# Narrow attention quads handled in pairs after the softmax, with part of the subtraction on ScalarE

### What is the reference?

```python
def _attend(q, k, v):
    sim = jnp.einsum('bhid,bhjd->bhij', q, k) * HD ** (-0.5)
    attn = jax.nn.softmax(sim, axis=-1)
    out = jnp.einsum('bhij,bhjd->bhid', attn, v)
    return out.transpose(0, 2, 1, 3).reshape(out.shape[0], -1, D)
h1 = _modulate(_ln(x), sh_msa, sc_msa)
q, k, v = jnp.split(h1 @ W_qkv + b_qkv, 3, axis=-1)
x = x + (_attend(_heads(q), _heads(k), _heads(v)) @ W_proj + b_proj)
h2 = _modulate(_ln(x), sh_x, sc_x)                  # then cross attention
...
h3 = _modulate(_ln(x), sh_mlp, sc_mlp)
x = x + (jax.nn.gelu(h3 @ W_fc1 + b_fc1, approximate=True) @ W_fc2 + b_fc2)
```

### What was edited?

Narrow quads go in pairs from the product with v on. v8 holds each head's eight columns and its column of ones at offset 9 of a width of 41, with zeros on both sides; two windows of 32 columns place the first quad's result in columns 0 to 8 and the second quad's in columns 9 to 17 of one PSUM group, accumulated by two matmuls. The product stands after the scores and the transposes of a slot, the copy, the turning back and the division happen once per pair, and a third buffer for the exponents keeps both quads of a pair alive. In a narrow slot that does not follow certain halves of an MLP's first projection (58 of the 64), VectorE subtracts in three score banks and ScalarE in the fourth, in two pieces of 128x128; the maxima are stored negated and the subtraction is an addition. ScalarE takes the first half of the exponents, the output copies (back8), its bank, and then the second half of the exponents. A narrow attention's output projection stands one slot later, the second projection of an MLP in halves one slot later again, and the layer norm statistics behind the narrow self attentions are taken two slots after the residual.

```diff
 def attention_out_slot(i):
-    return FIRST[i] + (QUADS + 1 if is_wide(i) else QUADS + 2)
+    return FIRST[i] + (QUADS + 1 if is_wide(i) else QUADS + 3)
 def down_slot(i):
-    return up_slot(i, 1) + 1
+    return up_slot(i, 1) + (2 if in_halves(i) else 1)
+def stats_slot(i):
+    at = out_slot(i)
+    return at + 2 if not is_mlp(i) and is_narrow(i) and attention(i) % 2 == 0 and at + 2 in QUAD else at
+def pair_end(n):
+    return n in NARROW_NO and QUAD[n][1] % 2 == 1
+def shared(n):
+    return n in NARROW_NO and not any(half == 1 or not in_halves(i) for i, half in ups_at(n - 1))
+PROBS_AT = {n: QUAD_NO[n] % (3 if n in NARROW_NO else 2) for n in sorted(QUAD)}
...
-        v8 = several("v8", 2, [P, NB, H, GROUP])
+        v8 = several("v8", 2, [P, NB, H, GROUP + 9])
-        probsT = several("probsT", 2, [P, 8, P])
+        probsT = several("probsT", 2, [P, 8, P]) + [qk[2][:].rearrange("p i c -> p (i c)").rearrange("p (j n) -> p j n", n=P)]
...
+            def shift_last(n):
+                k = QUAD_NO[n]
+                act.wait_ge(top_ready, k + 1)
+                if k >= 2:
+                    act.wait_ge(turned_ready, k - 1)
+                for b in range(NB):
+                    last = nc.scalar.activation(shifted[k % 2][:, 3 * NB + b, :], ps[:, SCORE + 3, b * P:(b + 1) * P], ACT.Identity,
+                                                bias=top[k % 2][:, 3 * NB + b:3 * NB + b + 1])
+                last.then_inc(last_shifted_ready, 1)
...
             for n in range(START, END):
-                if n - 2 in NARROW_NO:
-                    copy_heads8(n - 2)
                 if n - 1 in QUAD:
-                    exponents(n - 1)
+                    exponents(n - 1, 0)
                 for i in back8_at(n):
                     take_back8(i)
+                if n in SHARED_NO:
+                    shift_last(n)
+                if n - 1 in QUAD:
+                    exponents(n - 1, 1)
+                if pair_end(n - 2):
+                    copy_heads8(n - 2)
...
                 nc.vector.tensor_reduce(top[k % 2][:].rearrange("p (h b) -> p h b", h=banks), score_blocks(n), AX.X,
-                                        ALU.max).then_inc(top_ready, 1)
+                                        ALU.max, negate=True).then_inc(top_ready, 1)
...
-                nc.vector.tensor_tensor(shifted[k % 2][:].rearrange("p (h b) m -> p h b m", h=banks), score_blocks(n),
-                                        top[k % 2][:].rearrange("p (h b) -> p h b", h=banks).unsqueeze(3)
-                                        .to_broadcast([P, banks, 8 // banks, P]), ALU.subtract).then_inc(shifted_ready, 1)
+                some = 3 if n in SHARED_NO else banks
+                each = 8 // banks
+                nc.vector.tensor_tensor(shifted[k % 2][:, 0:some * each, :].rearrange("p (h b) m -> p h b m", b=each),
+                                        score_blocks(n)[:, 0:some],
+                                        top[k % 2][:, 0:some * each].rearrange("p (h b) -> p h b", b=each).unsqueeze(3)
+                                        .to_broadcast([P, some, each, P]), ALU.add).then_inc(shifted_ready, 1)
...
-                if n - 2 in NARROW_NO:
-                    divide8(n - 2)
+                if pair_end(n - 3):
+                    divide8(n - 3)
...
+                for i in late_stats_at(n):
+                    take_stats(i + PAIRS)
                 for i in outs_at(n) + downs_at(n):
                     add_residual(i)
-                    if i + PAIRS < ITEMS:
+                    if i + PAIRS < ITEMS and stats_slot(i) == n:
                         take_stats(i + PAIRS)
...
                 for b in range(NB):
-                    for r in range(4):
-                        last = mm(dst[GROUP * r:GROUP * r + GROUP, b * P:(b + 1) * P], v8[e % 2][:, b, 4 * r + q, :],
-                                  probsT[k % 2][:, NB * r + b, :], start=True, stop=True)
-                last.then_inc(heads_ready, 1)
+                    for v in range(2):
+                        cols = slice(9 - 9 * v, 9 - 9 * v + GROUP)
+                        for r in range(4):
+                            last = mm(dst[GROUP * r:GROUP * r + GROUP, b * P:(b + 1) * P], v8[e % 2][:, b, 4 * r + q - 1 + v, cols],
+                                      probsT[PROBS_AT[n - 1 + v]][:, NB * r + b, :], start=(v == 0), stop=(v == 1))
+                last.then_inc(heads_ready, 2)
...
             for n in range(START, END):
                 if n - 2 in WIDE_NO:
                     apply_probs(n - 2)
-                if n - 2 in NARROW_NO:
-                    apply_probs8(n - 2)
                 if n in QUAD:
                     scores(n)
                 if n - 1 in QUAD:
                     turn(n - 1)
+                if pair_end(n - 2):
+                    apply_probs8(n - 2)
...
-                if n - 2 in NARROW_NO:
-                    turn_heads8(n - 2)
+                if pair_end(n - 3):
+                    turn_heads8(n - 3)
```

More of the change, by code:

```diff
@@ L112, in down_slot, with late_stats_at @@
 def down_slot(i):
-    return up_slot(i, 1) + 1
+    return up_slot(i, 1) + (2 if in_halves(i) else 1)
+def stats_slot(i):
+    at = out_slot(i)
+    return at + 2 if not is_mlp(i) and is_narrow(i) and attention(i) % 2 == 0 and at + 2 in QUAD else at
+def late_stats_at(n):
+    return [i for i in ATT_ITEMS if stats_slot(i) == n and out_slot(i) < n]
 def norm_slot(i):
@@ L162 @@
 HALVES_MLP = numbered(i for i in MLP_ITEMS if in_halves(i))
+PAIR_NO = numbered(n for n in sorted(QUAD) if pair_end(n))
+PROBS_AT = {n: QUAD_NO[n] % (3 if n in NARROW_NO else 2) for n in sorted(QUAD)}
+PROBS_OF = {n: max((m for m in QUAD if m < n and PROBS_AT[m] == PROBS_AT[n]), default=None) for n in QUAD}
+SHARED_NO = numbered(n for n in sorted(QUAD) if shared(n))
 OUT_ORDER = [i for n in range(START, END) for i in outs_at(n) + downs_at(n)]
 OUT_NO = numbered(OUT_ORDER)
-NORM_NO = numbered(list(range(PAIRS)) + [i + PAIRS for i in OUT_ORDER if i + PAIRS < ITEMS])
+NORM_NO = numbered(list(range(PAIRS)) + [i + PAIRS for n in range(START, END) for i in late_stats_at(n) + [
+    j for j in outs_at(n) + downs_at(n) if stats_slot(j) == n] if i + PAIRS < ITEMS])
 NORMT_NO = numbered(i for n in range(START, END) for i in norms_at(n))
@@ L214, in ring_places @@
             place(("heads", n - 2), 2)
-        if n - 2 in NARROW_NO:
-            place(("heads8", n - 2))
         if n == BACK_AT + 1:
@@ L229, in ring_places @@
             place(("turned", n - 1, 1))
+        if pair_end(n - 2):
+            place(("heads8", n - 2))
         for i in back8_at(n):
@@ L248, in ring_places @@
                 place(("back", n - 2, half))
-        if n - 2 in NARROW_NO:
-            place(("o8", n - 2))
+        if pair_end(n - 3):
+            place(("o8", n - 3))
         for i, part in wide_v_at(n):
@@ L374, in build @@
         shifted = several("shifted", 2, [P, 8, P])
-        probsT = several("probsT", 2, [P, 8, P])
+        probsT = several("probsT", 2, [P, 8, P]) + [qk[2][:].rearrange("p i c -> p (i c)").rearrange("p (j n) -> p j n", n=P)]
         inv = several("inv", 2, [P, 8])
-        inv8 = several("inv8", 2, [P, 8])
+        inv8 = several("inv8", 2, [P, 16])
         o64 = several("o64", 2, [P, NB, 4 * HALF])
@@ L444, in build @@
         shifted_ready = sem("shifted_ready")
+        last_shifted_ready = sem("last_shifted_ready")
         turned_ready = sem("turned_ready")
@@ L476, in taken @@
             if kind == "heads8":
-                return heads8_copied, NARROW_NO[i] + 1
+                return heads8_copied, PAIR_NO[i] + 1
             if kind == "turned":
@@ L506, in taken @@
             if kind == "o8":
-                return o8_ready, NARROW_NO[i] + 1
+                return o8_ready, PAIR_NO[i] + 1
             if kind == "v":
@@ L559, in _ @@
             for c in range(2):
-                nc.gpsimd.memset(v8[c][:], 1.0).then_inc(consts_ready, 1)
+                nc.gpsimd.memset(v8[c][:, :, :, 0:9], 0.0).then_inc(consts_ready, 1)
+                nc.gpsimd.memset(v8[c][:, :, :, 17:18], 1.0).then_inc(consts_ready, 1)
+                nc.gpsimd.memset(v8[c][:, :, :, 18:GROUP + 9], 0.0).then_inc(consts_ready, 1)
                 nc.gpsimd.memset(v64[c][:, :, :, HALF:HALF + 1], 1.0).then_inc(consts_ready, 1)
-            pool.wait_ge(consts_ready, 9)
+            pool.wait_ge(consts_ready, 13)
             def normalize(i):
@@ L620, in rotate @@
                     pool.wait_ge(scores_ready, QUAD_NO[WIDE_SLOTS[WIDE_NO[m] - 3]] + 1)
+                elif c == 2:
+                    pool.wait_ge(heads_ready, QUAD_NO[max(x for x in NARROW_NO if x < m and PROBS_AT[x] == 2)] + 1)
                 for j in (0, 1):
@@ L657, in _ @@
                     normalize_ctx(CTX_SCALE_AT[n])
-                for i in outs_at(n) + downs_at(n):
-                    if i + PAIRS < ITEMS:
+                for i in late_stats_at(n) + outs_at(n) + downs_at(n):
```

(47 more changed lines are left out.)

### Where does the old version spend its time?

How to read it: one execution, slowest core, us unless ns; L and a number is a source line. 1 busy time by engine, 2 the same in 40 slices (tenths; PEclk the granted TensorE clock), 3 DMA queues, 4 the chain that set the end, 5 groups by cost and what they waited for, 6 DMA issues and landing times.

```text
span 807.7 us, 24281 instructions
## 1 busy us (share of the span) xinstructions
PE 736.1 (91%) x10152; PEld 595.0 (74%) x10152; DVE 505.6 (63%) x884; ACT 426.5 (53%) x864; POOL 341.9 (42%) x565
## 2 busy tenths in 40 slices
PE   5988878999999999999999999999999888888865
PEld 4776656778787788788887887787888777666654
DVE  4798866574765766665545544654554758888641
ACT  2455665656444444646647445545636545555661
POOL 5255324897977877778221110111020333242211
PEclk9999998999999999999999999999999999999987
DMA  8320000000000020000020000000000000000000
GB/s 331 135 107 2 2 2 2 1 3 2 2 2 3 2 106 2 2 2 2 2 102 5 2 2 2 2 2 2 2 2 2 2 2 2 2 3 2 8 9 13
DMA packets 5676, 17.73 MB, mean 22 GB/s; under 512 B 1473, under 2 KB 3777, under 8 KB 4801
## 3 DMA queue, kind: packets, MB, share of 16 engines
q1 hardware_dynamic: 5568, 16.18, 5.4%
HBM read 15.65 MB, written 0.52 MB: 20 GB/s over the span
## 4 chain that ended last, share of the span: by engine, by line
PE 79%; DVE 9%; ACT 6%; issue 5%; POOL 1%; DMA 0%; ACTq 0%; SPq 0%; POOLq 0%; DVEq 0%
PE ps L1073 9%; PE ps L1249 9%; PE ps L1186 8%; PE ps L1097 7%; PE ps L1227 7%; PE ps L1187 7%; PE ps L1040 5%; PE ps L1122 4%; PE ps L1059 4%; PE ps L1049 4%; PE ps L1135 4%; DVE top L894 4%; DVE shifted L904 4%; PE ps L1211 3%; PE ps L1085 2%
## 5 line engine op out<-in xcount | busy, mean ns | idle before, releaser
L682 ACT ACTIVATE probsT<-ps 128x512 f32<-128x512 f32 x256 | 139.0, 594 | 260.1 <-PE ps L1097 260.0
L894 DVE TENSOR_REDUCE top<-ps 128x8 f32<-128x1024 f32 x128 | 156.7, 1224 | 46.9 <-PE ps L1040 30.7
L904 DVE TENSOR_TENSOR shifted<-ps,top 128x1024 f32<-128x1024 f32 x128 | 156.7, 1225 | 4.4
L568 POOL TENSOR_TENSOR var_eps<-mean_var,epsilon 128x2 f32<-128x2 f32 x48 | 9.4, 196 | 279.1 <-DVE mean_var L850 278.0
L970 DVE TENSOR_TENSOR xs<-ps,xs 128x256 f32<-128x256 f32 x48 | 20.4, 424 | 125.7 <-PE ps L1249 88.3
L623 POOL TENSOR_TENSOR qk<-unrotated,small_sb 128x512 f32<-128x512 f32 x64 | 80.5, 1279 | 39.9 <-ACT unrotated L778 39.9
L1097 PE MATMUL ps<-small_sb,shifted 64*128 64x64 f32 x2048 | 90.2, 228 | 0.3 <-ACT heads L673 0.2
L1097 PEld LDWEIGHTS ps<-small_sb,shifted 64*128 64x128 f32 x2048 | 76.1, 140 | 12.4 <-issue 1.2
L1073 PEld LDWEIGHTS ps<-v,probsT 128*64 128x64 f32 x2048 | 65.3, 137 | 25.5 <-issue 13.9
L1073 PE MATMUL ps<-v,probsT 128*64 128x65 f32 x2048 | 73.8, 224 | 10.5 <-issue 5.6
L638 POOL TENSOR_SCALAR unrotated<-k,small_sb,zero 128x256 f32<-128x256 f32 x64 | 34.6, 556 | 112.7 <-ACT k L795 112.7
(11 more groups left out here) (112 smaller groups left out, 1335.4 us busy)
## 6 DMA issues: line engine op xcount, KB each, us to landing
wide_w<-weights_dram SPq DMA_DIRECT2D x4, 2048.0 KB, 8.8
w_sb<-weights_dram SPq DMA_DIRECT2D x3, 512.0 KB, 12.1
wide_w<-mod_w_dram SPq DMA_DIRECT2D x1, 1408.0 KB, 9.5
small_sb<-small_dram SPq DMA_DIRECT2D x1, 1233.5 KB, 6.5
w_sb<-weights_dram SPq DMA_DIRECT2D x4, 256.0 KB, 11.2
w_sb<-weights_dram SPq DMA_DIRECT2D x1, 768.0 KB, 13.5
xs<-x_dram SPq DMA_DIRECT2D x4, 128.0 KB, 3.2
out_dram<-xs SPq DMA_DIRECT2D x4, 128.0 KB, 1.8
```

Of the source, the lines that this page charges most:

```text
L682: nc.scalar.activation(probsT[k % 2][:, :, HALF * half:HALF * half + HALF], ring(("turned", n, half)).rearrange("p (j n) -> p j n", n=HALF ...
L894: nc.vector.tensor_reduce(top[k % 2][:].rearrange("p (h b) -> p h b", h=banks), score_blocks(n), AX.X, ALU.max).then_inc(top_ready, 1)
L904: nc.vector.tensor_tensor(shifted[k % 2][:].rearrange("p (h b) m -> p h b m", h=banks), score_blocks(n), top[k % 2][:].rearrange("p (h b) ...
```

### How long did it take before?

| | |
|---|---|
| time | 806.52 us, median of 3 (805.45 to 808.38) |
| profiled execution | 809.5 us, its span 807.7 us |
| TensorE busy, matmul | 736.1 us (91%) |
| VectorE busy | 505.6 us (63%) |
| ScalarE busy | 426.5 us (53%) |
| GpSimd busy | 341.9 us (42%) |
| chain that ended last | PE 79%, DVE 9%, ACT 6%, issue 5%, POOL 1% |

### Did it help?

The edit cost 1.1% of the run time.

The changed kernel took 816.14 us (median of 4, 814.0 to 818.31) against 807.18 us for the kernel before in the same comparison: 1.0111 times as long (95% interval 1.0088 to 1.0135), 1.1% slower where 791 us had been forecast. Its profiled execution had a span of 816.5 us, and a mean granted clock of 0.967 against 0.979.

The account below looks back on a forecast made before the run. The shortest narrow slots were taken as bound by the scores, maximum and subtraction loop, slots with projections by TensorE's queue. Savings of 8, 6 and 3 us less 2 us gave about 15 us: 791 us, range 776 to 805.

Parts of the forecast that it names:

- Outputs a slot later and a longer tail: MLP before the first wide layer keeps one slot ahead of its normalization, tail holds a doubled last product: 2 us lost.
- ScalarE's bank was to save a quarter of the subtraction: Narrow slots: 0.31 us off VectorE's subtraction in 58 of 64, about 8 us of the 32 us on that line.
- ScalarE is busy only 22 of 40 us: Narrow stretch from 60 to 100 us: taken as speaking against ScalarE ending late in most slots.
- the loop of scores, maximum and subtraction: Shortest narrow slot, score banks without second copy: 0.73, 1.22 and 1.23 us, about 3.2 us with handovers.
- the feared way: ScalarE's pieces end 0.5 us after VectorE in all 58 slots: loop loses 29 us, about 828 us; slower 0.10.
- Half of the turning back: Narrow slots: once per pair halves 0.39 us of TensorE per slot, some 12 us in all, half counted, 6 us.
- half of the divisions: Narrow slots: half of the division instructions go; where VectorE is full (88%), 3 us counted.

### Why was the prediction wrong?

The forecast was 791 us, 15 us faster; the kernel took 816.1, 9 us slower than the 807.2 of before. (A slot is the work on four heads of one attention and one pair of sequences; ScalarE's bank is the fourth of the four score banks, whose subtraction the change moved from VectorE to ScalarE.) Two things cost more than all that was gained. With GpSimd doing one normalization ahead of a rotation instead of behind it the kernel took 811.9 us, and with ScalarE's bank besides taken out of the 18 of its 58 slots that lie at MLP work or at a stage's edge it took 805.5 us, 0.9969 (0.9939 to 0.9998) of the time before. So the loss was a wait on GpSimd at the border from narrow to wide layers, and ScalarE's new work in slots in which TensorE waits for ScalarE (followed in the trace for one such slot; for the 18 together the run shows the cost). Both went with a lower clock of TensorE: 0.51 granted for 5 us behind the wait on GpSimd, and 0.85 over slots 24 to 32 with the bank at the MLP work in them, against 0.94 without.

- **Outputs a slot later and a longer tail were put at 2 us.** This is the first step that failed, a term mis-sized: the wait that it brought at the border cost 4.3 us of the median alone. The price of a later slot was not the slot but what stands ahead on another engine's list: the second MLP projection moved from slot 30 to 32, and on GpSimd the normalization behind it then stood behind slot 34's rotation, 5.0 us of work (2.51 and 2.50). TensorE waited 3.72 us and then ran 5 us at a granted clock of 0.51, the 1.2 GHz level: two matmuls of 128x256 took 0.85 us, where they had taken 0.43. Slot 33, the second of the wide layers, took 17.72 us, and 11.87 with the order turned round. The Trainium skill, "TensorE: Matmul & The Clock Gate", section "Part 1: The HAM clock gate", says that an idle TensorE is brought down to half its clock; the trace agrees, with the 0.51 behind the 3.72 us of idling.
- **ScalarE's bank was to save a quarter of the subtraction, 8 us; that ScalarE is busy only 22 of 40 us was held against its costing time in most slots.** The mechanism was right where the slot is the loop of scores, maximum and subtraction: 3.33 us became 3.07, and ScalarE's two pieces took 0.62 us together, less than VectorE's 0.96. The two narrow stretches (slots 0 to 22 and 96 to 118) were 3.1 and 1.8 us shorter with the bank in clear slots than with it in none, 4.9 of the 8 us. Nor did the feared way come true, in which the scores wait for ScalarE's end of the subtraction: in the changed kernel's trace their waits name VectorE's part, 17.6 us in all, and never ScalarE's, which ended later in ten slots only, ahead of an output projection that TensorE had to do first. The failing step was to read the risk from the busy share of a clear stretch. In slots with an MLP, TensorE waits for ScalarE's modulation or GELU; in the one followed in the trace the bank put a wait for VectorE's maximum in front of the modulation, and the MLP's projection began 4.14 us after the maximum instead of 3.59. With the bank in no slot the kernel took 815.2 us, as long as with it in 58; in the clear slots alone it was worth having.
- **Half of the turning back, 6 us of TensorE, and half of the divisions, 3 us of VectorE, were counted as time on the path.** They were not. Twelve slots away from MLP work (104 to 115; length, busy time of TensorE, of its weight loads, of VectorE, ScalarE and GpSimd, then clock and DMA) before, with the pairs and no bank for ScalarE, with the bank and no pairs (its product behind the scores), and with both, as changed:
```profile
679.22:721.49 42.27, 35.45 (x652) 27.00 (x652) 37.86 (x66) 22.61 (x51) 15.60 (x35) 1.00 0.01 2
688.20:729.93 41.73, 32.82 (x640) 25.93 (x640) 36.32 (x54) 20.68 (x45) 15.11 (x33) 1.00 0.01 2
694.17:737.59 43.42, 35.42 (x652) 26.40 (x652) 35.16 (x66) 29.38 (x75) 15.22 (x35) 1.00 0.01 2
691.32:730.66 39.34, 32.89 (x640) 25.96 (x641) 33.11 (x55) 27.21 (x69) 15.11 (x33) 1.00 0.01 2
```
  Pairs alone, with the product's new place, took 2.63 us of work from TensorE and 1.54 from VectorE, and the twelve slots became only 0.54 us shorter, 0.05 us per slot: the rest became waiting. Three slots of four stayed at 3.33 us, the loop of scores, maximum and subtraction; the fourth went from 4.09 to 3.91. In that fourth slot the doubled product now meets the output projection, as the chain of waits of the changed kernel shows (start, us, what; L1102 scores, L1164 transposes, L1150 the doubled product, L1173 and L744 turning the result and copying it, L1316 the output projection):
```profile
699.73 0.73 PE ps L1102 x16
700.45 0.64 PE ps L1164 x16
701.10 1.01 PE ps L1150 x32
702.11 0.38 PE ps L1173 x2
702.49 0.02 issue
702.51 0.38 ACT oT L744
702.89 0.14 issue
703.03 0.68 PE ps L1316 x4
703.71 0.70 PE ps L1102 x16
```
  This slot is TensorE's list end to end, 3.98 us from scores to scores, with 0.54 us of waiting for ScalarE's copy in it.
- **What the pairs were good for, and the prediction did not see.** ScalarE's bank alone in the kernel before took 845.7 us, because the product ahead of the scores then waits for exponents taken behind the bank. With the product moved behind the scores but one for each quad it took 830.4 us: TensorE awaited ScalarE's copy in the same slot, 16.1 us in 35 waits. In the twelve slots above, the bank saves time with the pairs (41.73 to 39.34 us) and costs time without them (42.27 to 43.42). The likely reason is the distance of a slot between copy and turning back, which the pairs bring and which also moved the outputs a slot on; no run changed that distance alone, nor the product's place alone. And of the 20.7 us that the 830.4 us kernel was behind in its trace, 14.5 lie at the MLPs before the wide layers and at the end, where the bank costs time with pairs too; no run left it out there without pairs.
- **The GELU slots.** In the four slots that follow the second half of the MLP's first projection in a narrow layer, TensorE's wait before it turns the attention's result grew from 1.7 us to 3.0 each. Behind the GELU ScalarE loads the exponents' table again, and the first half of the exponents comes before the place for that transpose is free. The table loads in these slots take 1.28 us each; the Trainium skill, "ScalarE: Activation LUTs", section "What ACT_TABLE_LOAD costs", gives 1283 ns and a drain of about 1380 ns besides, and the trace agrees on the first. These longer waits are seen in every variant with pairs; no run took them alone away, and what they cost of the time is open.
- **What remains open.** With both causes taken out the kernel is 0.3% faster than before, not 15 us. The narrow stretches then gain 6.3 us (83.57 against 89.85) and 5.2 us (93.87 against 99.11) in one trace each, and the MLP stretch, the wide stage's first slots and the tail take 1.8, 1.1 and 1.4 us of it; the medians differ by 2.5 us (805.51 against 807.98), and traces of one kernel by some us among themselves, so these parts are known to within two or three microseconds only.

### What carries over to other kernels?

When a stage is moved by a slot, look at the list of every engine that works for it, at what will then stand ahead of it there: the price here was 5 us of rotations on GpSimd, an engine 42% busy. Give an idle engine a share of the bottleneck's work slot by slot, only where the trace shows that the bottleneck does not wait for that engine; a busy share of 22 in 40 us says nothing of the slots in which it is on the path. Work taken off an engine that has slack in a loop turns into waiting, and on TensorE waiting can cost more than its length, when the clock falls behind it: 3.72 us of waiting gone made a slot 5.85 us shorter here.

### What did the runs show of the hardware?

A wait of TensorE cost more than its length: with 3.72 us of idling taken away, slot 33 became 5.85 us shorter. The granted clock had been 0.51 for 5 us behind the wait, the 1.2 GHz level; without it, it was 1.00 over the whole slot. And how long the clock stays down can differ between executions of the same list: from half a microsecond before slot 10's maximum the changed kernel's trace and that of the kernel with the normalization put first (the same lists up to slot 31) show
```profile
53.50:60.00 6.50, 5.96 (x70) 4.56 (x69) 5.25 (x10) 2.93 (x7) 5.34 (x13) 0.50 0.71 290
```
```profile
52.50:59.00 6.50, 5.87 (x81) 4.29 (x78) 5.33 (x10) 4.03 (x11) 5.35 (x13) 0.80 0.69 287
```
a granted clock of 0.50 in the first and 0.80 in the second, and slot 11 took 5.17 against 3.92 us. No idling came right before this fall: from 48 to 53 us of the changed kernel's trace TensorE was busy throughout at the full clock, in part with matmuls of only 8 columns. Why the clock fell there, and why it stayed down longer in one trace, is open.
```profile
48.00:53.00 5.00, 5.00 (x104) 4.32 (x98) 3.55 (x10) 2.78 (x7) 0.00 (x0) 1.00 0.19 43
```
